# VectorE makes the samples of the next group in the round in which scores of the present one are made

**Profiler page.** How to read it: one execution, slowest core, us unless ns; L and a number is a source line. 1 busy time by engine, 2 the same in 40 slices (tenths; PEclk the granted TensorE clock), 3 DMA queues, 4 the chain that set the end, 5 groups by cost and what they waited for, 6 DMA issues and landing times. The chain is left out here.

```text
span 23736.2 us, 316691 instructions
## 1 busy us (share of the span) xinstructions
PE 18208.9 (77%) x109200; PEld 14920.8 (63%) x109200; DVE 14956.2 (63%) x25771; ACT 11352.8 (48%) x29174; POOL 16067.0 (68%) x16420
## 2 busy tenths in 40 slices
PE   4666567798778977788777987779777887668878
PEld 2455446677566765676656775667656766557756
DVE  6655567655775567755776557765677555565563
ACT  1345545544455544554445444555445544544442
POOL 1777777776777667777677776777677767777700
PEclk7777778899888988899888998889888998879999
DMA  8246354866648764686647676486655865435767
GB/s 217 73 119 186 111 144 118 226 196 200 157 128 245 210 173 129 177 237 199 178 127 211 210 209 155 127 228 208 187 135 150 249 197 156 122 106 170 210 187 229
DMA packets 3006534, 4150.76 MB, mean 175 GB/s; under 512 B 553328, under 2 KB 2516848, under 8 KB 2869744
## 3 DMA queue, kind: packets, MB, share of 16 engines
q1 hardware_dynamic: 2472624, 3053.45, 44.8%
q0 software_dynamic: 524288, 1074.79, 16.1%
q10 hardware_dynamic: 8000, 2.06, 0.1%
HBM read 2707.29 MB, written 1421.34 MB: 174 GB/s over the span
## 5 line engine op out<-in xcount | busy, mean ns | idle before, releaser
L1294 POOL DMA_INDIRECT at_G<-table,at_idxg x16384 | 15968.5, 975 | 6318.5 <-issue 4854.2
L1350 ACT ACTIVATE at_E<-at_S,at_mx 128x64 f32<-128x64 f32 x16384 | 4055.3, 334 | 1258.0 <-DVE at_mx L1465 1228.7
L1412 PE MATMUL kc_attention<-kc_ident,at_M 128*128 128x128 f32 x16384 | 2923.4, 352 | 1844.4 <-DVE at_M L1473 1842.7
L1412 PEld LDWEIGHTS kc_attention<-kc_ident,at_M 128*128 128x128 f32 x16384 | 2735.4, 260 | 2035.1 <-DVE at_M L1473 1920.3
L1500 DVE SCALAR_TENSOR_TENSOR at_x<-kc_attention,kc_pb,at_x 128x256 f32<-128x256 f32 x1024 | 495.5, 484 | 5280.5 <-PE kc_attention L1435 5061.7
L1404 PE MATMUL kc_attention<-at_vals,at_PT 128*128 128x68 f32 x16384 | 2321.0, 301 | 848.0 <-DVE at_S L1457 471.9
L1356 ACT ACTIVATE at_KM<-kc_attention,kc_headmask 128x256 f32<-128x256 f32 x4096 | 1600.0, 473 | 2782.6 <-PE kc_attention L1412 2781.6
L1473 DVE TENSOR_TENSOR at_M<-at_G,kc_attention 128x2048 f32<-128x2048 f32 x1024 | 2335.7, 2281 | 920.4 <-DMA at_G<-table,at_idxg 848.0
L1404 PEld LDWEIGHTS kc_attention<-at_vals,at_PT 128*128 128x128 f32 x16384 | 2231.4, 217 | 1034.2 <-ACT at_PT L1340 530.8
L1427 PE MATMUL kc_attention<-at_KM,at_Qm 128*128 128x256 f32 x8192 | 2306.8, 432 | 326.3 <-ACT at_KM L1356 324.2
L1322 ACT ACTIVATE at_Qm<-kc_attention,at_qb 64x256 f32<-64x256 f32 x2048 | 957.9, 468 | 2945.7 <-PE kc_attention L1377 2927.2
(11 more groups left out here) (239 smaller groups left out, 27919.4 us busy)
## 6 DMA issues: line engine op xcount, KB each, us to landing
table<-tb_T SPq DMA_DIRECT2D x1984, 256.0 KB, 5.5
pl_mt<-pool_matrices SPq DMA_DIRECT2D x512, 596.0 KB
at_G<-table,at_idxg POOLq DMA_INDIRECT x16384
cv_xr<-x_padded SPq DMA_DIRECT2D x256, 640.0 KB
st_x<-in_x SPq DMA_DIRECT2D x256, 512.0 KB, 9.8
tb_x<-in_x SPq DMA_DIRECT2D x256, 512.0 KB, 6.9
at_x<-in_x SPq DMA_DIRECT2D x256, 512.0 KB
x_padded<-at_x SPq DMA_DIRECT2D x256, 512.0 KB
```

Source lines behind the costliest of these rows:

```text
L1294: pool.indirect_dma_start(self.G[n % 2][:, i, :, :].rearrange("p a c -> p (a c)"), None, entries, bass.IndirectOffsetOnAxis(ap=self.idxg[n ...
L1350: last = act.activation(self.E[:, p, h, p2, :], self.S[:, p, h, p2, :], ACT.Exp, bias=self.mx[:, i:i + 1])
L1412: mm = pe.matmul(self.kt_ps[:, p * P:(p + 1) * P], self.M[:, corner, 0, p * 2 * HEADS:(p + 1) * 2 * HEADS, :].rearrange("p n d -> p (n d)" ...
```

**Starting point.**

| what | value |
|---|---|
| time, median of 3 runs | 23714.31 us (23696.41 to 23762.98) |
| the profiled execution, its time | 23738.91 us |
| the profiled execution, its span | 23736.2 us |
| mean granted TensorE clock, share of full | 0.861 |
| PE busy (matmul) | 18208.9 us, 77% |
| DVE busy | 14956.2 us, 63% |
| ACT busy | 11352.8 us, 48% |
| POOL busy | 16067.0 us, 68% |
| the negation of the row maximum, DVE, line 1465, 1024 times | 203.9 us |

**Task.**

```python
coords = base[None] + wc[None] * sc[:, :, :, None, :, None] + off[:, :, :, None, :, None]
...
k_sel = _grid_sample_zeros(k, grid)      # four corners, each times its weight
v_sel = _grid_sample_zeros(v, grid)
...
dots = jnp.einsum('wnqd,wnkd->wnqk', q, kw) * SCALE
dots = dots + bias.transpose(2, 0, 1)[None]
attn = jax.nn.softmax(dots, axis=-1)
out = jnp.einsum('wnqk,wnkd->wnqd', attn, vw)
...
out = jnp.einsum('bchw,oc->bohw', out, proj_w) + proj_b[None, :, None, None]
```

**Modification.** VectorE's work is cut into `samples(w)` (the weighting multiply) and `values(w)` (the value sums). Those of group 0 run ahead of the first round; in round n, those of group n+1 run behind the output normalisation of group n-2 and before its residual add. The multiply waits until keys and values of the group before are out of the single buffer `M`. TensorE's sum and transpose of keys moves to the front of the round, before the product with the values, and ScalarE's masking copy to before the exponentials. The row maximum is written negated by the reduction, and the separate negation goes. Some pace points move. The diff, without the declarations of the semaphore `max_ready`, which is dropped:

```diff
@@ -1338,6 +1338,15 @@
             if v >= 0:
                 act.wait_ge(self.ptps_ready, v + 1)
                 act.activation(self.PT[:, :, :, :].rearrange("p a h q -> p a (h q)"), self.pt_ps, ACT.Copy).then_inc(self.pt_ready, 1)
+            if w < NGROUP:
+                act.wait_ge(self.ktps_ready, w + 1)
+                if w:
+                    act.wait_ge(self.dots_ready, w)
+                for h in range(HEADS):
+                    last = act.activation(self.KM[:, :, h, :], self.kt_ps.rearrange("p (w k) -> p w k", w=GP), ACT.Copy, scale=headmask[:, h:h + 1])
+                last.then_inc(self.km_ready, 1)
+                if (w + 1) % WGR == 0 and w + 1 < NGROUP:
+                    weights(w + 1)
             pace.upto(n + .125)
             if 0 <= u < NGROUP:
                 act.wait_ge(self.s_ready, u + 1)
@@ -1345,19 +1354,11 @@
                     act.wait_ge(self.ptps_ready, u)
                 for i in range(4 * GP):
                     if i and i % GP == 0:
-                        pace.upto(n + (.15, .2, .25)[i // GP - 1])
+                        pace.upto(n + (.2, .275, .35)[i // GP - 1])
                     p, h, p2 = i // (2 * HEADS), i // 2 % HEADS, i % 2
                     last = act.activation(self.E[:, p, h, p2, :], self.S[:, p, h, p2, :], ACT.Exp, bias=self.mx[:, i:i + 1])
                 last.then_inc(self.e_ready, 1)
-            pace.upto(n + .375)
-            if w < NGROUP:
-                act.wait_ge(self.ktps_ready, w + 1)
-                for h in range(HEADS):
-                    last = act.activation(self.KM[:, :, h, :], self.kt_ps.rearrange("p (w k) -> p w k", w=GP), ACT.Copy, scale=headmask[:, h:h + 1])
-                last.then_inc(self.km_ready, 1)
-                if (w + 1) % WGR == 0 and w + 1 < NGROUP:
-                    weights(w + 1)
-            pace.upto(n + .5)
+            pace.upto(n + .45)
             if v >= 0:
                 act.wait_ge(self.atps_ready, v + 1)
                 act.activation(self.AT[:, :, :, :].rearrange("p a s q -> p (a s q)"), self.at_ps, ACT.Copy).then_inc(self.at_ready, 1)
@@ -1394,6 +1395,15 @@
                     for h in range(HEADS):
                         mm = pe.transpose(self.pt_ps[:, p, h * P:(h + 1) * P], self.E[:, p, h, :, :].rearrange("p a k -> p (a k)"), ident[:, :])
                 mm.then_inc(self.ptps_ready, 1)
+            if w < NGROUP:
+                pe.wait_ge(self.samples_used, w + 1)
+                if w:
+                    pe.wait_ge(self.km_ready, w)
+                for p in range(2):
+                    for corner in range(CORNERS):
+                        mm = pe.matmul(self.kt_ps[:, p * P:(p + 1) * P], self.M[:, corner, 0, p * 2 * HEADS:(p + 1) * 2 * HEADS, :].rearrange("p n d -> p (n d)"), ident[:, :],
+                                       start=corner == 0, stop=corner == CORNERS - 1)
+                mm.then_inc(self.ktps_ready, 1)
             pace.upto(n + .125)
             if v >= 0:
                 pe.wait_ge(self.pt_ready, v + 1)
@@ -1404,21 +1414,12 @@
                         mm = pe.matmul(self.o_ps[:, p, 2 * h:2 * h + 2, :, :], self.PT[:, p, h, :],
                                        self.vals[v % VS][:, :, :, :].rearrange("p a (w s h) d -> p a w s h d", w=2, s=2)[:, :, p, :, h, :], start=True, stop=True)
                 mm.then_inc(self.o_ready, 1)
-            pace.upto(n + .25)
-            if w < NGROUP:
-                pe.wait_ge(self.samples_used, w + 1)
-                for p in range(2):
-                    for corner in range(CORNERS):
-                        mm = pe.matmul(self.kt_ps[:, p * P:(p + 1) * P], self.M[:, corner, 0, p * 2 * HEADS:(p + 1) * 2 * HEADS, :].rearrange("p n d -> p (n d)"), ident[:, :],
-                                       start=corner == 0, stop=corner == CORNERS - 1)
-                mm.then_inc(self.ktps_ready, 1)
             pace.upto(n + .375)
             if v >= 0:
                 pe.wait_ge(self.att_ready, v + 1)
                 for p in range(2):
                     mm = pe.transpose(self.at_ps[:, p * P:(p + 1) * P], self.att[:, p, :, :].rearrange("p n d -> p (n d)"), ident[:, :])
                 mm.then_inc(self.atps_ready, 1)
-            pace.upto(n + .5)
             if w < NGROUP:
                 pe.wait_ge(self.km_ready, w + 1)
                 if u >= 0:
@@ -1447,6 +1448,31 @@
         dve.tensor_scalar(self.wqs[:, :], c["wq"][:, :], self.aff[:, 0:1], HD ** -0.5, ALU.mult, ALU.mult).then_inc(self.wqs_ready, 1)
         dve.wait_ge(self.qb_summed, 1)
         dve.tensor_scalar(self.qb[:, :], self.kt_ps[:, 0:1], c["bqs"][:, 0:1], HD ** -0.5, ALU.add, ALU.mult).then_inc(self.qb_ready, 1)
+        def samples(w):
+            k, place = w // NGR, w % NGR
+            if w % WGR == 0:
+                dve.wait_ge(self.weights_ready, w // WGR + 1)
+            dve.wait_ge(self.gathered[place], pos["gathered"] + (k + 1) * (16 * GATHERS))
+            if w:
+                dve.wait_ge(self.km_ready, w)
+                dve.wait_ge(self.kv_ready, w)
+            weights = self.w_ps[:, w % WGR * GATHERS * CORNERS:(w % WGR + 1) * GATHERS * CORNERS]
+            dve.tensor_tensor(M[:, :, :, :, :].rearrange("p a s n d -> p n a s d"), self.G[w % 2][:, :, :, :].rearrange("p n a (s d) -> p n a s d", s=2),
+                              weights.rearrange("p (n a s d) -> p n a s d", a=CORNERS, s=1, d=1).broadcast_to([P, GATHERS, CORNERS, 2, HD]), ALU.mult).then_inc(self.samples_used, 1)
+
+        def values(w):
+            dve.wait_ge(self.samples_used, w + 1)
+            dve.tensor_tensor(M[:, 0:2, 1, :, :], M[:, 0:2, 1, :, :], M[:, 2:4, 1, :, :], ALU.add).then_inc(self.summed, 1)
+            dve.wait_ge(self.summed, w + 1)
+            if w >= VS:
+                dve.wait_ge(self.o_ready, w - VS + 1)
+            for p2 in range(2):
+                r = slice(p2 * Q, (p2 + 1) * Q)
+                last = dve.tensor_tensor(self.vals[w % VS][r, p2, :, 0:HD], M[r, 0, 1, :, :], M[r, 1, 1, :, :], ALU.add)
+            last.then_inc(self.kv_ready, 1)
+
+        samples(0)
+        values(0)
         for n in range(NGROUP + 2):
             w, u, v = n, n - 1, n - 2
             if 0 <= u < NGROUP:
@@ -1460,27 +1486,8 @@
                 last.then_inc(self.dots_used, 1)
                 pace.upto(n)
                 dve.wait_ge(self.dots_used, u + 1)
-                dve.tensor_reduce(self.mx[:, :], S[:, :, :, :, :].rearrange("p b h a k -> p (b h a) k"), AX.X, ALU.max).then_inc(self.max_ready, 1)
-                dve.wait_ge(self.max_ready, u + 1)
-                dve.tensor_scalar(self.mx[:, :], self.mx[:, :], -1.0, None, ALU.mult).then_inc(self.s_ready, 1)
+                dve.tensor_reduce(self.mx[:, :], S[:, :, :, :, :].rearrange("p b h a k -> p (b h a) k"), AX.X, ALU.max, negate=True).then_inc(self.s_ready, 1)
             pace.upto(n + .125)
-            if w < NGROUP:
-                k, place = w // NGR, w % NGR
-                if w % WGR == 0:
-                    dve.wait_ge(self.weights_ready, w // WGR + 1)
-                dve.wait_ge(self.gathered[place], pos["gathered"] + (k + 1) * (16 * GATHERS))
-                weights = self.w_ps[:, w % WGR * GATHERS * CORNERS:(w % WGR + 1) * GATHERS * CORNERS]
-                dve.tensor_tensor(M[:, :, :, :, :].rearrange("p a s n d -> p n a s d"), self.G[w % 2][:, :, :, :].rearrange("p n a (s d) -> p n a s d", s=2),
-                                  weights.rearrange("p (n a s d) -> p n a s d", a=CORNERS, s=1, d=1).broadcast_to([P, GATHERS, CORNERS, 2, HD]), ALU.mult).then_inc(self.samples_used, 1)
-                dve.wait_ge(self.samples_used, w + 1)
-                pace.upto(n + .25)
-                dve.tensor_tensor(M[:, 0:2, 1, :, :], M[:, 0:2, 1, :, :], M[:, 2:4, 1, :, :], ALU.add).then_inc(self.summed, 1)
-                dve.wait_ge(self.summed, w + 1)
-                for p2 in range(2):
-                    r = slice(p2 * Q, (p2 + 1) * Q)
-                    last = dve.tensor_tensor(self.vals[w % VS][r, p2, :, 0:HD], M[r, 0, 1, :, :], M[r, 1, 1, :, :], ALU.add)
-                last.then_inc(self.kv_ready, 1)
-            pace.upto(n + .375)
             if v >= 0:
                 dve.wait_ge(self.o_ready, v + 1)
                 for s in range(2):
@@ -1492,6 +1499,11 @@
                     r = slice(s * Q, (s + 1) * Q)
                     last = dve.tensor_tensor(self.att[r, :, :, :], self.o_ps[r, :, :, s, 0:HD], self.rec[r, :, :, :].broadcast_to([Q, 2, 2 * HEADS, HD]), ALU.mult)
                 last.then_inc(self.att_ready, 1)
+            pace.upto(n + .25)
+            if w + 1 < NGROUP:
+                samples(w + 1)
+                pace.upto(n + .375)
+                values(w + 1)
             pace.upto(n + .5)
             if v >= 0:
                 k, place = v // NGR, v % NGR
```

(4 more changed lines are left out.)

**Outcome.** Faster: a run takes 0.83% less time than it did.

The kernel after takes 23528.41 us (median of 7 runs, 23500.01 to 23621.75), the kernel before 23731.87 us in the 7 runs it shares with it: ratio 0.9917, 95% interval 0.9892 to 0.9941. It is faster by 0.8%, about 203 us. The forecast was 23230 us, 2% faster; its range, 22820 to 23680, holds the time, but the gain is less than half of the one forecast.

A forecast was written before the change was run, and what follows sets the result against it. GpSimd was taken to bound the kernel during attention: 23714 us less 460 us of its waits for the multiply and 20 us for the negation gave 23234, rounded to 23230 us, range 22820 to 23680.

The forecast's parts named there:

- the time set by GpSimd: During attention, GpSimd's 16384 gathers busy 15968.5 us plus 4854.2 us of issue time, 20,823 us untouched by the change.
- its wait for the multiply: GpSimd waiting for VectorE's multiply to free a gather buffer: 1149.9 us in 468 waits, which the change can give back.
- the starts of images: At eight image starts, gathers already done wait for the block to begin; an estimated 225 us of waits stays.
- the other 925 us: GpSimd's waits in rounds longer than a group's gathers; about half counted as recovered, 460 us.
- 20 us for the negation: Removing VectorE's separate negation, 203.9 us and only partly in long rounds, takes 20 us from the time.
- a stretch with TensorE busy 288.23 of 300 us: A stretch with 217 gathers, 233 in a neighbouring one; TensorE's own work is the limit, which reordering doesn't shorten.
- The way to the other side: Multiply behind output normalisation, exponentials behind masking copy: 0.3 us later buffers in 1024 rounds, about 24020 us; slower 0.10.
- TensorE finds its operand ready: Before the transposing matmuls, TensorE idled 1844.4 us, 1842.7 for the multiply; making the multiply earlier has the operand ready.
- VectorE stops paying for TensorE: Before the residual add, VectorE idled 5280.5 us for the last product; the next group's multiply goes in that idle time.

**Why the prediction was right about the mechanism and wrong about the size.**

**Main cause of the outcome.** The move of VectorE's multiply of the samples makes the gain: with the separate negation put back into the new order the kernel took 23515.99 us, ratio 0.9907 (0.9889 to 0.9926). The masking copy's place and the pace points moved with it, and no run takes these apart. The gain is small because the move makes the rounds shorter than GpSimd can feed them, and so only about a seventh of what it is worth without that limit is seen. With 8 of the 16 gathers of each group left out, the new order took 21148.68 us and the old 22674.51 us: 1526 us apart. With all gathers they are 203 us apart (23528.41 and 23731.87 us, ratio 0.9917, 0.9892 to 0.9941). The 16 gathers of a group take GpSimd 20.4 us (0.976 us each and 0.300 us of issue between). Over groups 8 to 80 of an image a round took 21.29 us before and takes 20.88 now; with half the gathers the new order does it in 18.77. By GpSimd's own rows it spends 20.83 us on a group there now, 0.26 us of it on its small instructions for the other layers, with the waits for them, and only 0.06 us waiting for the multiply (0.85 before): in these groups nearly nothing of that wait is left to win.

**Right, but not alone: GpSimd bounds the kernel.** The prediction had the time set by GpSimd, and its wait for the multiply, which frees a gather buffer, as what there is to win. That wait fell from 1149.9 to 708.5 us. But in the old order GpSimd was not much above the rest: with half its gathers the rounds of groups 8 to 80 still took 20.78 us where they had taken 21.29, and the kernel 22674.51 us, 4.5% less.

**Right in size: how much of the wait goes.** The prediction left about 225 us of it to the starts of images (groups 0 to 8 had 221.9 us, and keep 209.6), and counted on about half of the other 925 us, 460 us; 441.4 us went in all, 429 of them outside the starts. That it was half is partly luck, for the share was not worked out: nearly all went in groups 8 to 80 (421.7 to 35.6 us) and little in groups 80 to 128 (505.6 to 462.7).

**Wrong: that each microsecond of that wait is a microsecond of the program.** This is the step that failed: the sum took the recovered wait, 460 us, whole from the time, and 20 us for the negation besides. Between the first and the last gather 235.1 us were saved, not 441.4. The rest can be read off GpSimd's own rows, between the first and the last gather:

| what grew on GpSimd | us |
|---|---|
| issue time that had been hidden in the waits: 187 fewer waits, 4854.2 to 4908.9 | 54.7 |
| gathers themselves, 15968.5 to 15985.1 | 16.6 |
| waits for the attention's statistics at the ends of seven images, 84.9 to 173.0 | 88.1 |
| waits for the statistics of the next image's input, none to 32.1 | 32.1 |
| waits for the convolution's statistics and for an index, 2.0 to 14.4 | 12.4 |
| GpSimd's other instructions, 86.1 to 88.5 | 2.4 |
| sum | 206.3 |

441.4 less 206.3 is 235.1, as measured; 24.8 us more after the last gather leave the 210 us by which the two profiled executions differ.

**The largest of these, 88 us, is a shift and not a gain lost.** Since the multiply of group n+1 stands in round n, it runs ahead of the scores and outputs by one more part of a round. At group 127 of an image the multiply is 48.4 us earlier than before, counted from the image's first multiply (mean of images 1 to 6), but the row maximum of that group only 33.1 us, and the next image starts 34.2 us earlier. The wait of GpSimd that went because the multiply was ahead, and not because a round was shorter, comes back when the image drains. One image end shows it, VectorE's timeline from the last multiply on (start us, duration, engine, line, names, idle time before it), first before:

```profile
17053.48 2.28 DVE L1473 TENSOR_TENSOR at_M<-at_G,kc_attention 128x2048 f32<-128x2048 f32 x1
...
17063.58 0.49 DVE L1500 SCALAR_TENSOR_TENSOR at_x<-kc_attention,kc_pb,at_x 128x256 f32<-128x256 f32 x1 [4.11 <-PE kc_attention L1435]
...
17073.92 0.48 DVE L1500 SCALAR_TENSOR_TENSOR at_x<-kc_attention,kc_pb,at_x 128x256 f32<-128x256 f32 x1 [2.39 <-PE kc_attention L1435]
...
17085.12 0.48 DVE L1500 SCALAR_TENSOR_TENSOR at_x<-kc_attention,kc_pb,at_x 128x256 f32<-128x256 f32 x1 [2.39 <-PE kc_attention L1435]
```

And after:

```profile
16868.23 2.29 DVE L1460 TENSOR_TENSOR at_M<-at_G,kc_attention 128x2048 f32<-128x2048 f32 x1
...
16877.41 0.48 DVE L1512 SCALAR_TENSOR_TENSOR at_x<-kc_attention,kc_pb,at_x 128x256 f32<-128x256 f32 x1 [2.65 <-PE kc_attention L1436]
...
16893.69 0.48 DVE L1512 SCALAR_TENSOR_TENSOR at_x<-kc_attention,kc_pb,at_x 128x256 f32<-128x256 f32 x1 [3.71 <-PE kc_attention L1436]
...
16903.69 0.48 DVE L1512 SCALAR_TENSOR_TENSOR at_x<-kc_attention,kc_pb,at_x 128x256 f32<-128x256 f32 x1 [2.39 <-PE kc_attention L1436]
...
16914.89 0.48 DVE L1512 SCALAR_TENSOR_TENSOR at_x<-kc_attention,kc_pb,at_x 128x256 f32<-128x256 f32 x1 [2.38 <-PE kc_attention L1436]
```

Three residual adds stand behind the last multiply before, the last 31.6 us after it; now there are four, the last 46.7 us after it. GpSimd waits for the statistics behind them, here 29.83 us where it had waited 15.39:

```profile
17092.07 0.56 POOL L160 TENSOR_TENSOR at_mv<-at_mv,kc_minus_half 128x1 f32<-128x1 f32 x1 [15.39 <-DVE at_mv L144]
```

```profile
16921.83 0.56 POOL L160 TENSOR_TENSOR at_mv<-at_mv,kc_minus_half 128x1 f32<-128x1 f32 x1 [29.83 <-DVE at_mv L144]
```

With the last group of each image alone put back in its old place, the gaps between images (from the last multiply of one to the first of the next) shrank by 106 us, GpSimd's wait for the multiply rose by 121.6 us, and the time stayed at 23543.24 us (ratio 0.9921 to before, 0.9898 to 0.9945). That this much could be had back at the image's end had been my reading of the two traces, and it was wrong.

**Right: TensorE is the limit in one part of an image.** The prediction took a stretch with TensorE busy 288.23 of 300 us as one that reordering can't shorten. There, groups 88 to 112, a round takes 21.9 us and 21.8 us with half the gathers in the old and the new order, and 22.1 and 21.9 us with all of them, so the gathers and the order of the work make little difference there. That TensorE's own work fills these rounds is read from its busy share; no run made that work shorter. The matching stretch after has TensorE busy 289.50 us and 219 gathers (217 before). Of the 441 us, 386 came from groups 8 to 80 and 43 from groups 80 to 128. Matmul busy time alone would be weak evidence, since the same 109200 matmuls have 17219.6 to 18244.1 us of it in the runs. The Trainium skill, page "Perfetto Trace Analysis", section "Identifying the Most-Contended Engine", says that matmul busy time is not a good measure of how close TensorE is to its peak. These runs agree: between the old and the new order the same matmuls lose 2.3% of it with all gathers and 4.3% with half of them.

**The negation.** The prediction counted 20 us for it, of its 203.9 us of VectorE time. Its removal alone, in the old order, gave a ratio of 0.9987 (0.9973 to 1.0001), 32 us by the medians, and put back in the new order it left the time at 23515.99 us. That its busy time, 203.9 us, equals the measured gain is chance.

**The way to the other side** that the prediction named was the multiply behind the output normalisation, which waits for TensorE, and the exponentials behind the masking copy, each holding the buffers back. The first wait is there: VectorE now waits 3031.4 us for TensorE before the reciprocal with which the normalisation starts, where it had waited 257.9. First before, then after:

```profile
DVE at_rec L1488 <- PE kc_attention L1404: 257.9, 68, 6.9
```

```profile
DVE at_rec L1495 <- PE kc_attention L1414: 3031.4, 812, 12.0
```

But GpSimd's wait fell all the same, for VectorE's 5280.5 us of idle time before the residual add went down to 1136.1. So the prediction was right that TensorE finds its operand ready (1844.4 us of idle time before the transposing matmuls went down to 89.4), and only partly right that VectorE stops paying for TensorE: most of that wait moved to the reciprocal, and VectorE idles 8758.7 us in all where it had idled 8780.0.

**What to carry to other kernels.**

Before a round is shortened, set its time beside the floor of the engine that feeds it: here 20.4 us, or 20.8 with GpSimd's other work, against 21.3, so that a reordering worth 2.0 us a round could give only part of one. The wait of the bounding engine is the upper bound of a gain and not the gain: each wait hides the issue time that follows anyway (54.7 us in 187 waits here), and a producer that is moved ahead of its consumers by part of a round takes the wait away once per pass and gives it back when the pass drains. To see what an order of work is worth, and where, leave out half of the bounding engine's work in both orders and compare the rounds stage by stage.

**What the runs showed of the hardware that was not expected.**

TensorE's clock changed with the order of the work. In the kernel before, 606 of the 1024 sets of 16 transposing matmuls (line 1412) started after TensorE had idled for the multiply. Windows of the kernel before: the first two have one such set each, of two rounds; the other three follow one later round, with a set in the last of them. The columns are busy us by engine (TensorE, its weight loads, VectorE, ScalarE, GpSimd), then the granted clock, DMA share and GB/s:

```profile
12037.10:12039.10 2.00, 2.00 (x19) 1.99 (x18) 1.36 (x5) 0.93 (x4) 1.45 (x2) 1.00 0.17 49
12021.50:12025.20 3.70, 3.67 (x19) 3.67 (x19) 2.93 (x7) 0.00 (x0) 2.79 (x4) 0.54 0.20 55
```

```profile
14410.30:14413.50 3.20, 3.17 (x16) 3.01 (x16) 3.17 (x5) 0.76 (x4) 2.52 (x3) 0.59 0.21 63
14413.50:14417.10 3.60, 0.01 (x1) 0.00 (x0) 3.59 (x2) 3.17 (x14) 2.76 (x3) 0.50 0.18 55
14417.15:14420.90 3.75, 3.75 (x16) 3.49 (x16) 3.62 (x8) 0.00 (x0) 2.84 (x4) 0.50 0.67 152
```

At a granted clock of 1.00, with no idle before them, the 16 matmuls took 2.05 us; at 0.54, after 2.32 us of idle, 3.67 us. In the later round the clock had already fallen behind 2.49 us of idle (0.59 from 14410.30 on), stayed at 0.50 through 3.63 us of idle, and the 16 matmuls took 3.79 us at 0.50. The rows at 1.00 and 0.50 are the full and the half level, 2.4 and 1.2 GHz; 0.54 and 0.59 are means of windows in which the level changed. The Trainium skill names the same two levels on the page "TensorE: Matmul & The Clock Gate", section "What's actually happening", and the trace agrees.

Worked out from the whole trace of the kernel before, the 404 sets with no idle time over 0.05 us ahead of them took 299 ns a matmul at a mean granted clock of 0.92, and the 376 sets behind more than 2 us of idle time 414 ns at 0.55. The change moves the idle time from these 16 matmuls to the 8 transposes of the exponentials (2 sets of them behind more than 2 us of idle time before, 321 after): the mean of the 16 went from 352 to 315 ns, that of the 8 from 282 to 334 ns, and TensorE's busy time fell from 18208.9 to 17791.4 us with the same 109200 matmuls. With half the gathers the old order had a mean granted clock of 0.882 and the new one 0.911, and TensorE idled 4675.9 us in the old and 3879.7 us in the new. Part of the 1526 us between them may then be the clock; how much of it wasn't told apart.
